# Pairwise sums on VectorE, expert-major router logits and a rotated weight load in a hybrid layer kernel

**Profile.** How to read it: one execution, slowest core, us unless ns; L and a number is a source line. 1 busy time by engine, 2 the same in 40 slices (tenths; PEclk the granted TensorE clock), 3 DMA queues, 4 the chain that set the end, 5 groups by cost and what they waited for, 6 DMA issues and landing times. The chain is left out here.

```text
span 2406.3 us, 28737 instructions
## 1 busy us (share of the span) xinstructions
PE 1943.0 (81%) x8486; PEld 1090.7 (45%) x8487; DVE 1277.0 (53%) x2369; ACT 1030.4 (43%) x1821; POOL 746.3 (31%) x949
## 2 busy tenths in 40 slices
PE   2777887888888399689997979796779793299998
PEld 1344444444454256344454444454345452166665
DVE  4645555554562322206877777777767794022222
ACT  1143334334434122266775757574557471022222
POOL 0002011111111124233635545454325553044443
PEclk9689989989999699899999999998889896699999
DMA  4804134044040273455553635351245452622221
GB/s 138 158 2 106 35 75 100 32 83 93 15 106 29 67 244 51 113 164 161 156 152 117 175 113 168 117 165 53 88 139 164 122 156 71 221 47 42 45 44 24
DMA packets 173547, 249.64 MB, mean 104 GB/s; under 512 B 17872, under 2 KB 120592, under 8 KB 170256
## 3 DMA queue, kind: packets, MB, share of 16 engines
q1 hardware_dynamic: 142896, 203.64, 29.7%
q0 software_dynamic: 30528, 44.49, 9.4%
HBM read 188.21 MB, written 61.55 MB: 104 GB/s over the span
## 5 line engine op out<-in xcount | busy, mean ns | idle before, releaser
L1982 DVE TENSOR_TENSOR_SCAN ma_hs<-ma_dA,ma_dBx 128x1024 f32<-128x1024 f32 x128 | 301.6, 2357 | 0.0
L460 DVE TENSOR_REDUCE rowmax<-mx 128x1 f32<-128x384 f32 (+3 forms) x352 | 211.6, 638 | 156.0 <-PE mx L609 152.7
L388 ACT ACTIVATE probs<-sc 128x384 f32<-128x384 f32 (+1 forms) x384 | 184.1, 528 | 247.6 <-PE sc L640 245.7
L2141 PE MATMUL ma_yp<-ma_hC,cf 128*128 128x512 f32 x512 | 250.1, 611 | 0.0
L1992 DVE TENSOR_TENSOR ma_hC<-ma_hs,ma_bC 128x1024 f32<-128x1024 f32 x128 | 155.7, 1217 | 151.9 <-issue 151.5
L1313 DVE TENSOR_TENSOR f_hid<-f_gate,f_up_p 128x512 f32<-128x512 f32 x76 | 52.2, 687 | 336.3 <-PE f_up_p L1363 336.3
L607 PE MATMUL mx<-KS,QS 96*128 96x384 bf16 (+3 forms) x512 | 147.6, 336 | 69.7 <-DVE rowmax L460 62.1
L1358 PE MATMUL f_gate_p<-f_w,f_exT 128*128 x304 | 147.0, 607 | 35.6 <-DMA f_w<-in_w_dram 34.3
L1913 ACT ACTIVATE ma_dA<-ma_dt,ma_A 128x511 f32<-128x511 f32 x256 | 170.3, 715 | 0.4
L652 PE MATMUL O<-probs,V 128*32 128x512 f32 (+3 forms) x1024 | 160.1, 457 | 12.1 <-ACT probs L388 12.1
L1154 POOL DMA_INDIRECT expert_rows_f<-f_xh,f_slot_now x128 | 149.4, 1167 | 41.8 <-issue 41.8
(11 more groups left out here) (271 smaller groups left out, 3546.8 us busy)
## 6 DMA issues: line engine op xcount, KB each, us to landing
ma_tw<-in_w_dram SPq DMA_DIRECT2D x204, 512.0 KB, 4.0
f_w<-in_w_dram SPq DMA_DIRECT2D x48, 512.0 KB, 5.0
qk_parts<-parts SPq DMA_DIRECT2D x8, 1536.0 KB, 6.1
f_xin<-expert_rows_f POOLq DMA_DIRECT2D x76, 132.5 KB, 2.4
ma_txin<-expert_rows_f SPq DMA_DIRECT2D x68, 132.5 KB, 3.7
QS<-qk_parts SPq DMA_DIRECT2D x16, 384.0 KB, 8.5
KS<-qk_parts SPq DMA_DIRECT2D x16, 384.0 KB, 10.3
QS<-qk_parts SPq DMA_DIRECT2D x16, 256.0 KB, 10.8
```

Of the source, the lines that this page charges most:

```text
L388: nc.scalar.activation(probs[h % 4][:, c0:c1], sc[n][:, 0:c1 - c0], ACT.Exp, scale=HD ** -0.5).then_inc(exp_done, 1)
L460: nc.vector.tensor_reduce(rowmax[:, i, h:h + n], mx[u % 2][:, 0:n * (i + 1) * P].rearrange("p (h k) -> p h k", h=n), AX.X, ALU.max).then_i ...
L1982: nc.vector.tensor_tensor_scan(hs[n % 2][:, :, :].rearrange(flat), dA[n % AHEAD][:, :, :].rearrange(flat), dBx[n % 2][:, :, :].rearrange(f ...
L2141: last = nc.tensor.matmul(yp[:, c, :], ident, hC[n % 2][:, c, :], start=n == 0, stop=n == NS - 1)
```

**Starting point.**

- time, median of 3 runs: 2405.46 us (2403.8 to 2407.49)
- the profiled execution, its own time: 2408.22 us
- its span in the trace: 2406.3 us
- TensorE matmul busy: 1943.0 us (81%)
- VectorE busy: 1277.0 us (53%)
- ScalarE busy: 1030.4 us (43%)
- GpSimd busy: 746.3 us (31%)
- mamba states, first scan to last sum: 1094 to 2005 us of the span
- routing of the last batch: 2005 to 2048 us
- second expert stage: 2048 us to the end

**Task.**

```
x = x + attention(layernorm(x))
x = x + experts(layernorm(x))     # top 2 of 8: combine * ((silu(x w1_e) * (x w3_e)) w2_e)
x = x + mamba(layernorm(x))
x = x + experts(layernorm(x))

# mamba, D = 256 channels, 16 states, over 512 positions t:
h[t, d, n] = dA[t, d, n] * h[t-1, d, n] + dBx[t, d, n]
y[t, d]    = sum over n of h[t, d, n] * C[t, n]  +  D_param[d] * xc[t, d]
```

**Change tried.** In the mamba stage VectorE adds the products of two neighbouring states (`pair`), and TensorE sums eight pairs a batch where it summed sixteen products. `add_up` runs one state later. The router's logits of the second expert stage are made with the experts on partitions (two matmuls of 512 columns), copied by ScalarE and turned back in four transposes. The turns ahead of them come one state earlier. The second expert stage loads its weights from expert 5 on (5, 6, 7, 0, ...), and its table of experts is renumbered to match. GpSimd's `known` for the first three of the second stage's tiles stands at the state in which the first of them begins, six states earlier than before.

```diff
-    def read_tables(self, dve, bank):
+    def read_tables(self, dve, bank, loaded_first=0):
...
+        if loaded_first:
+            then(nc.vector.tensor_scalar(self.tsum[:, :], wide[:, 0, :], float(loaded_first - E), -float(E), ALU.is_ge, ALU.mult))
+            then(nc.vector.tensor_tensor(self.tsum[:, :], self.tsum[:, :], wide[:, 0, :], ALU.add))
+            then(nc.vector.tensor_scalar(self.tile_expert[:, :], self.tsum[:, :], float(2 * E - loaded_first), None, ALU.add))
...
+    def logits_by_expert(self, pe, r):
+
+        pe.wait_ge(self.xT_ready, HC * (r + 1))
+        for c in range(HC):
+            last = self.nc.tensor.matmul(self.logit_bank[0:E, :], self.router[:, c, :], self.xT[:, c, :], start=c == 0, stop=c == HC - 1)
+        last.then_inc(self.by_expert, 1)
+
+    def logits_out(self, act, r):
+        act.wait_ge(self.by_expert, r + 1)
+        self.nc.scalar.copy(self.lgT[:, :], self.logit_bank[0:E, :]).then_inc(self.lgT_ready, 1)
+
+    def turn_logits(self, pe, r):
+        pe.wait_ge(self.lgT_ready, r + 1)
+        for i in range(QT):
+            last = self.nc.tensor.transpose(self.logit_bank[:, i * E:(i + 1) * E], self.lgT[:, i * P:(i + 1) * P], self.ident[0:E, 0:E])
+        last.then_inc(self.routed, 1)
...
-                    sp.dma_start(w[:, e], w_dram[e].rearrange("(c p) f -> p c f", p=P)).then_inc(w_in, 16)
+                    sp.dma_start(w[:, e], w_dram[(e + loaded_first) % E].rearrange("(c p) f -> p c f", p=P)).then_inc(w_in, 16)
...
-                    i = tile_at(tile_step(b, n), 6)
-                    if i is not None:
-                        if i == LATE:
-                            for k in range(NY - 1):
-                                known(LATE + k)
-                        add_rows(i)
+                    if tile_step(b, n) == begins(LATE):
+                        for k in range(NY - 1):
+                            known(LATE + k)
+                    if tile_at(tile_step(b, n), 6) is not None:
+                        add_rows(tile_at(tile_step(b, n), 6))
...
-                        if n in (13, 14):
-                            way2.turned_out(act, b - 1, (n - 13,))
+                        if n in (12, 13):
+                            way2.turned_out(act, b - 1, (n - 12,))
                         if n == 15:
+                            way2.logits_out(act, b - 1)
                             way2.ratios(act, b - 1)
...
-                if n >= 2 or not isinstance(b, int) or b >= 1:
-                    dve.wait_ge(summed, g - 1)
+                if g >= 2:
+                    dve.wait_ge(paired, g // 2)
                 nc.vector.tensor_tensor(hC[n % 2][:, :, :], hs[n % 2][:, :, :], both(bC), ALU.mult).then_inc(hC_ready, 1)
+
+            def pair(b, par, n):
+
+                k = (NS * b + n) // 2
+                dve.wait_ge(hC_ready, NS * b + n + 1)
+                if k >= 2:
+                    dve.wait_ge(summed, k - 1)
+                nc.vector.tensor_tensor(hCC[k % 2][:, :, :], hC[0][:, :, :], hC[1][:, :, :], ALU.add).then_inc(paired, 1)
...
                         read(b, par, n)
                         if n < NS - 1:
                             scan(b, par, n + 1)
+                        if n % 2:
+                            pair(b, par, n)
...
             def add_up(b, par, n):
-                g = NS * b + n
-                pe.wait_ge(hC_ready, g + 1)
-                if n == 0 and b >= 1:
+
+                if n < 0 or n % 2 == 0:
+                    return
+                k = (NS * b + n) // 2
+                pe.wait_ge(paired, k + 1)
+                if n == 1 and b >= 1:
                     pe.wait_ge(y_added, HC * b)
                 for c in range(HC):
-                    last = nc.tensor.matmul(yp[:, c, :], ident, hC[n % 2][:, c, :], start=n == 0, stop=n == NS - 1)
+                    last = nc.tensor.matmul(yp[:, c, :], ident, hCC[k % 2][:, c, :], start=n == 1, stop=n == NS - 1)
                 last.then_inc(summed, 1)
...
-                    if b >= 1 and n in (10, 11):
+                    if b >= 1 and n in (9, 10):
...
+                    if b >= 1 and n == 12:
+                        way2.logits_by_expert(pe, b - 1)
                     if b >= 1 and n == 13:
-                        way2.logits(pe, b - 1)
+                        way2.turn_logits(pe, b - 1)
                     spread_c(b, par, n + 1)
-                    add_up(b, par, n)
+                    add_up(b, par, n - 1)
```

More of the change, by code:

```diff
@@ L68 @@
 PAUSE = 6
+LOADED_FIRST = 5
 INSIDE = LATE + AHEAD_OF_TWO
@@ L833, in begin @@
         self.lg = sb("lg", [P, QT, E])
+        self.lgT = sb("lgT", [E, S]) if full_first else None
         self.top = [sb(f"top{c}", [P, QT]) for c in range(2)]
@@ L859, in begin @@
         self.xT_ready = sem("xT_ready")
+        self.by_expert = sem("by_expert")
+        self.lgT_ready = sem("lgT_ready")
         self.routed = sem("routed")
@@ L1076, in read_tables @@
         wide = bank[:, 288:288 + 2 * MTILES].rearrange("p (k t) -> p k t", k=2)
-        then(nc.vector.tensor_scalar(self.tile_expert[:, :], wide[:, 0, :], float(E), None, ALU.add))
+        if loaded_first:
+            then(nc.vector.tensor_scalar(self.tsum[:, :], wide[:, 0, :], float(loaded_first - E), -float(E), ALU.is_ge, ALU.mult))
+            then(nc.vector.tensor_tensor(self.tsum[:, :], self.tsum[:, :], wide[:, 0, :], ALU.add))
+            then(nc.vector.tensor_scalar(self.tile_expert[:, :], self.tsum[:, :], float(2 * E - loaded_first), None, ALU.add))
+        else:
+            then(nc.vector.tensor_scalar(self.tile_expert[:, :], wide[:, 0, :], float(E), None, ALU.add))
         then(nc.vector.tensor_copy(self.tile_expert_f[:, :], wide[:, 0, :]))
@@ L1166, in finish_sp, with build_experts @@
         sp.wait_ge(self.pads_in, 16 * E)
-def build_experts(nc, sems, tag, cf, weights, weights_in, w_in, xs, total, tile_expert, tile_row, is_expert, stored, clear, load_next, n_tiles):
+def build_experts(nc, sems, tag, cf, weights, weights_in, w_in, xs, total, tile_expert, tile_row, is_expert, stored, clear, load_next, n_tiles, loaded_first):
     ident = cf[:, CF_ID:CF_ID + P]
@@ L1495, in build_mamba @@
         hC = [sb(f"hC{i}", [P, HC, S]) for i in range(2)]
+        hCC = [sb(f"hCC{i}", [P, HC, S]) for i in range(2)]
         yT = sb("yT", [P, HC, S])
@@ L1581, in build_mamba @@
         hC_ready = sem("hC_ready")
+        paired = sem("paired")
         summed = sem("summed")
@@ L1935, in _ @@
             way2.turned_out(act, B - 1)
+            way2.logits_out(act, B - 1)
             way2.ratios(act, B - 1)
@@ L2035, in states @@
                     drive(b + 1, 1 - par, 0)
-                dve.wait_ge(summed, NS * (b + 1))
+                dve.wait_ge(summed, NS // 2 * (b + 1))
                 if b >= 1:
@@ L2061, in _ @@
             dve.wait_ge(t_known, INSIDE)
+            dve.wait_ge(t_out, INSIDE)
             way2.find_tiles(dve, len(FULL_AT))
-            way2.read_tables(dve, pp)
+            way2.read_tables(dve, pp, LOADED_FIRST)
         @block.tensor
@@ L2211, in states @@
                     between(n, b, par, nxt, more, {}, prepare)
-                    if b >= 1 and n in (10, 11):
-                        if n == 10:
+                    if b >= 1 and n in (9, 10):
+                        if n == 9:
                             if nxt:
@@ L2217, in states @@
                                 pe.wait_ge(way2.placed, b - 1)
-                        way2.turn(pe, b - 1, 1 - par, (n - 10,))
+                        way2.turn(pe, b - 1, 1 - par, (n - 9,))
+                    if b >= 1 and n == 12:
+                        way2.logits_by_expert(pe, b - 1)
                     if b >= 1 and n == 13:
-                        way2.logits(pe, b - 1)
+                        way2.turn_logits(pe, b - 1)
                     spread_c(b, par, n + 1)
-                    add_up(b, par, n)
+                    add_up(b, par, n - 1)
                 expert_step(tile_step(b, NS - 1))
@@ L2247, in _, with build_ffn @@
             way2.turn(pe, B - 1, (B - 1) % 2)
-            way2.logits(pe, B - 1)
+            way2.logits_by_expert(pe, B - 1)
+            way2.turn_logits(pe, B - 1)
             way2.count(pe, B - 1)
             way2.widen_tables(pe, pp, 2)
-def build_ffn(nc, sems, tag, cf, weights_in, xs, total, way, stored, clear=(), load_next=None, first=0, n_tiles=MTILES):
+def build_ffn(nc, sems, tag, cf, weights_in, xs, total, way, stored, clear=(), load_next=None, first=0, n_tiles=MTILES, loaded_first=0):
     with ExitStack() as ctx:
@@ L2264, in build_ffn @@
         build_experts(nc, sems, tag, cf, (w1, w3, w2), weights_in[1:], w_in, xs, total, way.tile_expert[:, first:], way.tile_row[:, first:],
-                      way.is_expert[:, first:, :], stored, clear, load_next, n_tiles)
+                      way.is_expert[:, first:, :], stored, clear, load_next, n_tiles, loaded_first)
```

(3 more changed lines are left out.)

**Predicted.** Neither engine was taken as always full: VectorE waits for TensorE in 71 of 128 mamba states and sets the pace in 57. The sum was 2405 - 34 - 13 - 25 + 2 = 2335 us, range 2308 to 2362.

**After the run.** The edit cost 0.86% of the run time.

The changed kernel takes 2426.99 us (median of 5 runs, 2422.64 to 2432.7), the kernel before 2407.49 us beside it: a ratio of 1.0086, 95% interval 1.0068 to 1.0105. It is slower by 0.9%, where 2335 us was forecast. The profiled execution of after spans 2429.9 us.

A forecast was written before the change was run, and what follows sets the result against it.

The forecast's parts named there:

- The rotated load: Behind the mamba block: the first expert load releases TensorE near 2054.6 us, not 2088.8, 34 us less, all on the path.
- The stall of batch 5: Mamba stage, batch 5: making GpSimd's row weights six states earlier removes one stall of VectorE and TensorE, about 13 us.
- The sums: Mamba stage: TensorE's sums are halved and VectorE pays 64 additions; 60 us relief less 35 us price, 25 us net gain.
- TensorE's relief: Mamba states: half the sums' 1.95 us a state goes; some 0.85 us counted in each of 71 states, 60 us.
- The other outcome that was named: Mamba stage: VectorE sets the pace in all states, 78 us paid, no relief, 2436 us; chance of slower 0.04.
- The price of an addition: VectorE in the mamba stage: 1.22 us for each of 64 additions, 78 us in all, 0.61 us a state.

**Why the prediction was wrong.**

A state's interval, in what follows, is the time from its product with C to the next, in the mean of batches 1 to 7; states count from 0 to 15, batches from 0 to 7.

The main cause: the 64 additions, one in each odd state of the mamba stage, cost 67 us (2360.3 us without the additions, in a kernel that leaves the even states' products out of y, and 2427.0 us with them), while taking half the sums from TensorE gave 8 us (2368.0 us with all sixteen sums put back and no additions, 2360.3 us with eight sums and no additions). The other parts of the change gained 38 us (2405.6 to 2368.0 us). The three add up to the measured time by construction: 2405.6 - 38 - 8 + 67.

- **The rotated load, forecast at 34 us less with 1 or 2 us more in the tail: right.** From the last sum to the first gate matmul of the last tiles the traces have 87.2 us before and 54.8 us after, 32.4 us less. In after it is the gathering of the tile's rows, not a load of weights, that lands last there.
- **The stall of batch 5, forecast at 13 us: right for the stall, less for the stage.** The interval behind state 10 of that batch fell from 19.98 to 6.40 us. A part was given back in states 9, 11 and 12: with sixteen sums put back, the mean intervals there are 0.4 to 0.8 us above those of before, and from the first product to the last that kernel took 889.7 us where before took 896.9 us, 7 us less. With the rotated load this makes about the 38 us measured, where 45 us was forecast.
- **The sums, forecast at 25 us less: wrong by size and by sign; they cost 59 us** (2427.0 us against 2368.0 us with them alone put back). The step that failed counted TensorE's relief (0.85 us a state) in the 71 states in which VectorE had waited, and the price of an addition, averaged over all states, in the other 57. This spreads both evenly. But every addition stands in an odd state, together with the tile's product (0.67 us) and, in states 3 and 11, the layer norm sums. In states 1, 5 and 7 VectorE had over 1.1 us to wait in the kernel without additions, and there the additions lengthened the interval by 0.1 to 0.5 us; in states 3, 9 and 11 it had 0.5 us or less, and the intervals rose by 0.9, 0.5 and 2.5 us. In state 3 of batch 3 VectorE was busy for 6.83 of 7.05 us in before, TensorE throughout, and the interval rose to 7.90 us with TensorE busy for 5.72. The states behind pay too: of the 71 us between the profiled executions without and with additions, from the first product to the last, 41 lie in the odd states (22 in state 11) and 30 in the even ones, in states 4, 8 and 12 above all (9, 13 and 12 us). TensorE's real sums stayed in the even states; what it lost were the sums of the odd states and of state 0, and in their place it waits for dBx: 134.3 us in after against 47.3 us before. With each addition moved one state later, into the even states, the kernel took 2399.7 us, 27 us less with the same work.
- **The other outcome that was named, VectorE setting the pace in all states, so that 78 us are paid and the relief gives nothing (2436 us), came within 9 us** of the measured time, with a chance of 0.04 for any slowing. Its two terms were near (67 us paid, 8 us relief), but not its reason: VectorE still waits in 56 states, 130.6 us in all.
- **The price of an addition, forecast at 1.22 us: 1.46 us in the mean.** 55 of the 64 take 1.2 us; seven in state 11 take 3.3 us and two in state 7 take 2.1 us. The ones of state 11 stand behind GpSimd's operation on the same shape; in the one looked at (batch 4) the addition of 3.30 us ended 1.1 us after GpSimd's operation did, while the product with C, which reads one tensor from PSUM, stayed at 1.22 us beside another GpSimd operation. By the Trainium skill ("SBUF — State Buffer", section "Who interferes with whom") a VectorE operation of two inputs that both lie in SBUF contends with a GpSimd operation that reads SBUF, and the lock on the port pair they share is exclusive. The trace agrees, with 3.30 us against 1.20 us.
- **What was not in the sum: TensorE's clock.** The granted clock of the stage fell from 0.95 to 0.87, because the dropped sums had kept TensorE at work; with the sums put back it was 0.95 again. In batch 3, behind idle times of TensorE of 2.3 to 5.2 us, states 1, 4 and 12 ran at a mean of 0.67, 0.80 and 0.66, that is, in part at the lower of its two levels (1.2 and not 2.4 GHz); the first four matmuls of an expert tile's gate took 3.44 and 3.62 us in states 4 and 12, and 1.88 us in states 2, 6 and 8 of the same batch. With products of zeros added by TensorE in states 0, 3, 9 and 11, five a batch, which leave the result unchanged, the clock of the stage came back to 0.92 and the time fell by 29 us to 2398.1 us, for 83.5 us of useless TensorE work; some 20 us lie in the states whose clock came back, 9 us in one stall behind GpSimd less (a profiled execution each). With zeros in all odd states but the last, and none in state 0, the kernel took 2422.4 us, within the noise of the 2427.0 us: state 1 stayed slow, and states 2, 6 and 11 rose by 0.9 to 1.4 us.
- **Where TensorE's relief went.** Without additions, states 2, 6 and 11 gained 0.9 to 1.3 us each against the kernel with sixteen sums; state 1 gave 1.65 us back, as the clock fell behind state 0, and state 10 gave back 1.1 us. Zeros in states 0 and 9 brought state 1 back to 6.13 us, but the time did not fall (2365.0 us): state 8 then rose from 5.37 to 8.02 us, where TensorE waits for ScalarE and ScalarE for GpSimd's split of B and C, queued behind a tile's row addition. The clock took the relief, and where zeros gave it back, GpSimd's queue took it (one profiled execution each); the prediction had neither.

Not separated: how much of the 67 us each of the addition's own time, the wait for GpSimd, the clock and state 8 would cost alone. The runs overlap there, since a state that gets faster can meet GpSimd's chain. In after, and with zeros in states 0, 3, 9 and 11, state 8 comes in steps: 13 to 14 us in one or two batches, 4 to 6 us in the others. The ten executions with those zeros fall into two groups, 2392.8 to 2399.0 and 2403.8 to 2406.9 us, as one such step more or less would give; that this is the reason is not shown, since one execution of each kernel was profiled.

**What to carry to other kernels.**

When two engines run in lockstep, state by state, a relief and a price are booked in the state in which they stand: take the interval of each kind of state and see which engine is busy throughout it before work is moved, since an average of waits says nothing of the place. Work taken from TensorE may be work that kept its clock up; look at the granted clock of the states behind the gap, and count the slower matmuls there. Behind the limit that is lifted, name the next one (here GpSimd's queue), or the gain is counted twice.

**What the runs showed of the hardware.**

- The kernel got faster by TensorE doing more: 40 products of zeros (83.5 us of TensorE work) shortened it by 29 us (2427.0 to 2398.1 us), some 20 us of it in the states whose clock came back. In state 12 of batch 3, the granted clock rose from 0.66 to 1.00 and the interval fell from 7.25 to 4.92 us. The Trainium skill ("TensorE: Matmul & The Clock Gate", section "HAM oscillation — how this bites in real kernels") describes that idle gaps within a kernel bring the clock down; the rows agree.
- A gap in one state is paid in the next: in the kernel without additions state 1 took 7.60 us in the mean, and 6.13 us with products of zeros in states 0 and 9. The kernel as a whole did not gain by it (2360.3 and 2365.0 us).
- One float32 addition of 128x1024 took 1.20 us in most of 64 cases and 3.30 us in seven, behind a GpSimd operation of the same shape; in batch 4 GpSimd's operations around it took 4.35 and 3.21 us.
